# First image's scores in fp32 from buffers of later stages, second image's stacks loaded beside the first attention

### What does this kernel compute?

```python
x = x + _L0_conv_ref(_gn(x), w_qkv, w_out, b_out)    # attention: 4 heads of 32 rows
x = x + _L1_conv_ref(_gn(x), weight)                 # convolution of signs
x = x + _L2_conv_ref(_gn(x), weight1, weight2)       # ternary convolution
x = x + _L3_conv_ref(_gn(x), ...)                    # selective scan

def _L0_conv_ref(x, w_qkv, w_out, b_out):
    ...
    q = q * SCALE
    sim = jnp.einsum('bhdi,bhdj->bhij', q, k)
    attn = jax.nn.softmax(sim, axis=-1)
    out = jnp.einsum('bhij,bhdj->bhid', attn, v)
    ...
    out = jnp.einsum('oc,bchw->bohw', w_out, out) + b_out[None, :, None, None]
    return out
```

### What does the change do?

For the first image q and k stay in fp32 in SBUF: k in `xc`, q in `gate`, which phase G first writes later. A second set of weights, `w_turned`, has the columns of q and k turned by two heads, so that a unit's two score products read different groups of 32 rows. The first image's stores and stacks are gone, ScalarE's setup stands in one piece ahead of the copies of v, and the second image's stacks are loaded without a wait for the first attention.

```diff
 PACK = [
-    ("w_qkv", 3 * C), ("w_out", C), ...
+    ("w_qkv", 3 * C), ("w_turned", 2 * C), ("w_out", C), ...
...
+        q_sb = gate
+        k_sb = xc[:, 0, :]
...
+        projections = [("k", 0), ("q", 0, 0), ("k", 1), ("q", 0, 1), ("q", 1, 0), ("q", 1, 1), ("v", 0), ("v", 1)]
...
@@ SP
-            for m in range(2):
-                store_part(0, "k", m)
-            load_stacks(0, "k", range(0, 2))
-            store_part(0, "q", 0)
-            load_stacks(0, "k", range(2, 5))
-            store_part(0, "q", 1)
-            load_stacks(0, "k", range(5, 8))
-            load_stacks(0, "q", range(8))
-
             sp.wait_ge(act_ready, ACT_SETUP)
             sp.dma_start(x_ahead, x[1]).then_inc(x_in_loaded.sem, 16)
             store_parts(1)
 
-            sp.wait_ge(max_ready.sem, max_ready.at(0, UNITS - 1))
             for name in "kq":
                 load_stacks(1, name, range(8))
...
@@ ScalarE
-            for n, (step, _) in enumerate(act_prep):
-                prep_step(0, step)
-                if 4 <= n < 4 + ACT_SETUP:
-                    setup_step(n - 4)
...
+            for n, step in enumerate(projections):
+                m = step[-1]
+                if step == ("v", 0):
+                    for i in range(ACT_SETUP):
+                        setup_step(i)
+                act.wait_ge(first_pe.sem, first_pe.at(0, step))
+                cols = slice(m * HALF, (m + 1) * HALF)
+                if step[0] == "v":
+                    dst = v_t[:, 4 * m:4 * m + 4, :].rearrange("p c n -> p (c n)")
+                else:
+                    dst = k_sb[:, cols] if step[0] == "k" else q_sb[:, step[1], cols]
+                first_done(act.activation(dst, first_bank(n), ACT.Copy))
...
@@ TensorE, score
+                if s == 0 and is_first(j):
+                    pe.wait_ge(first_act.sem, first_act.at(0, ("v", 1)))
...
                 for m in range(2):
                     keys = slice(m * HALF, (m + 1) * HALF)
+                    if is_first(j):
+                        group = (h + 2 * m) % HEADS * DH
+                        last = pe.matmul(scores[s % 2][:, m, :], q_sb[group:group + DH, m, rows],
+                                         k_sb[group:group + DH, keys], start=True, stop=True)
+                        continue
                     pe.matmul(scores[s % 2][:, m, :], q_main[:, h, rows], k_main[:, h, keys], start=True, stop=False)
                     last = pe.matmul(scores[s % 2][:, m, :], q_rest[:, h, rows], k_rest[:, h, keys], start=False, stop=True)
...
@@ TensorE, start
-            for step, _ in pe_prep:
-                prep_step(0, step)
+            for n, step in enumerate(projections):
+                m = step[-1]
+                if n >= 2:
+                    pe.wait_ge(first_act.sem, first_act.at(0, projections[n - 2]))
...
+                    weights, turned_by = p("w_qkv"), step[:2] in (("q", 1), ("k", 1))
+                    if turned_by:
+                        weights = p("w_turned")
+                    w_at = "qk".index(step[0]) * C
+                    last = pe.matmul(first_bank(n), weights[:, w_at:w_at + C], xn[:, m * HALF:(m + 1) * HALF], start=True, stop=True)
+                first_done(last)
+            phases_ag(0, None)
             pe.wait_ge(dve_ready, DVE_SETUP)
-            phases_ag(0, None)
...
@@ VectorE
+            dve.tensor_scalar(p("w_turned")[:, 0:C], p("w_turned")[:, 0:C], SCALE, None, ALU.mult).then_inc(q_scaled, 1)
...
@@ pack_parameters
+    q, k, _ = np.split(a["L0_conv_w_qkv"].T, 3, 1)
+    cols["w_turned"] = np.concatenate([np.roll(q, 2 * DH, 1), np.roll(k, 2 * DH, 1)], 1)
```

More of the change, by code:

```diff
@@ L40 @@
 PACK = [
-    ("w_qkv", 3 * C), ("w_out", C), ("w_in", 2 * D_INNER), ("w_x", DHALVES * DBL_ROWS), ("w_dt", D_INNER),
+    ("w_qkv", 3 * C), ("w_turned", 2 * C), ("w_out", C), ("w_in", 2 * D_INNER), ("w_x", DHALVES * DBL_ROWS), ("w_dt", D_INNER),
     ("w_y", DHALVES * C), ("ident", C), ("group_mean", C), ("channel_mean", C), ("sum_states", 32),
@@ L200, in build @@
         halves = [(name, m) for name in "kq" for m in range(2)]
+        projections = [("k", 0), ("q", 0, 0), ("k", 1), ("q", 0, 1), ("q", 1, 0), ("q", 1, 1), ("v", 0), ("v", 1)]
+        first_act = steps("first_act", ["sum", "mean", "square", "log", "rstd", *projections])
+        first_pe = steps("first_pe", ["mean", "var", *projections])
+        first_dve = steps("first_dve", ["xn"])
         prep_act = steps("prep_act", ["sum", "mean", "square", "log", "rstd",
[L202 to L207, removed]
+                                      *[(part, *half) for half in halves for part in ("high", "mid")], ("v", 0), ("v", 1)], credit=-15)
+        prep_pe = steps("prep_pe", ["mean", "var", *halves, ("v", 0), ("v", 1)], credit=-8)
+        prep_dve = steps("prep_dve", ["xn", *[("left", *half) for half in halves]], credit=-5)
+        prep_pool = steps("prep_pool", [("low", *half) for half in halves], credit=-4)
+        parts_stored = [steps(f"parts_stored_{m}", "kq", 16, credit=-2) for m in range(2)]
+        stacked = steps("stacked", range(16), 16, credit=-16)
+        for counted in (prep_act, prep_pe, prep_dve, prep_pool, *parts_stored, stacked):
+            assert counted.credit == -len(counted.names)
         scores_ready = steps("scores_ready", range(UNITS))
@@ L288, in prep_bank, with first_bank @@
         def prep_bank(j, n=0):
-            return mix if is_second(j) or (is_first(j) and n % 2 == 1) else prep
+            return mix if is_second(j) else prep
+        def first_bank(n):
+            return mix if n % 2 == 1 else prep
         def prep_x(j):
@@ L385, in store_part @@
             def store_part(j, name, m):
-                if not is_first(j) and (name, m) == halves[0]:
+                if not is_second(j) and (name, m) == halves[0]:
                     sp.wait_ge(stacked.sem, stacked.at(j - 1, 15))
@@ L510, in phase_g @@
                 pool.tensor_tensor(u[:, 0, :], dt[:, 0, :], xc[:, 0, :], ALU.mult).then_inc(g_pool.sem, 1)
-            for j in range(2):
-                for half in halves:
-                    prep_step(j, ("low", *half))
+            for half in halves:
+                prep_step(1, ("low", *half))
             with pool.Fori(0, IMAGES - 2) as i:
@@ L566, in prep_step @@
                         act.wait_ge(parts_stored[m].sem, parts_stored[m].at(j, "k"))
-                    elif not is_first(j):
+                    elif not is_second(j):
                         act.wait_ge(parts_stored[m].sem, parts_stored[m].at(j - 1, "q"))
@@ L705, in phases_ag, with first_done @@
                         take_c(i, {C_SLOT: (0, 1), C_SLOT + 1: (2, 3)}.get(s, ()))
-            for n, (step, _) in enumerate(act_prep):
-                prep_step(0, step)
-                if 4 <= n < 4 + ACT_SETUP:
-                    setup_step(n - 4)
+            def first_done(ins):
+                ins.then_inc(first_act.sem, 1)
+            act.wait_ge(x_in_loaded.sem, x_in_loaded.at(0, "x"))
+            first_done(act.activation(xn, x_in[:, :], ACT.Copy, accum_out=a_small[:, 0:1]))
+            act.wait_ge(first_pe.sem, first_pe.at(0, "mean"))
+            first_done(act.activation(a_small[:, 1:2], prep[:, 0:1], ACT.Copy, scale=-1.0 / L))
+            act.wait_ge(first_act.sem, first_act.at(0, "mean"))
+            first_done(act.activation(xn, x_in[:, :], ACT.Square, bias=a_small[:, 1:2], accum_out=a_small[:, 2:3]))
+            act.wait_ge(first_pe.sem, first_pe.at(0, "var"))
+            first_done(act.activation(a_small[:, 3:4], prep[:, 1:2], ACT.Ln, scale=1.0 / L, bias=eps[:, 0:1]))
+            act.wait_ge(first_act.sem, first_act.at(0, "log"))
+            first_done(act.activation(a_small[:, 3:4], a_small[:, 3:4], ACT.Exp, scale=-0.5))
+            for n, step in enumerate(projections):
[10 more added lines that the diff above has]
+                first_done(act.activation(dst, first_bank(n), ACT.Copy))
             act.wait_ge(dve_ready, DVE_SETUP)
@@ L728, in _ @@
             pe.wait_ge(par_loaded, 16)
-            pe.wait_ge(q_scaled, 1)
+            pe.wait_ge(q_scaled, 2)
             def prep_step(j, step):
@@ L736, in prep_step @@
                 if step == "mean":
+                    if is_second(j):
+                        pe.wait_ge(first_act.sem, first_act.at(0, ("v", 1)))
                     if not isinstance(j, int):
@@ L750, in prep_step @@
                         pe.wait_ge(prep_dve.sem, prep_dve.at(j, "xn"))
-                    elif not is_first(j) or n >= 2:
-                        pe.wait_ge(prep_dve.sem, prep_dve.at(j, ("left", *halves[n - (2 if is_first(j) else 1)])))
+                    else:
+                        pe.wait_ge(prep_dve.sem, prep_dve.at(j, ("left", *halves[n - 1])))
                     name, m = step
@@ L774, in score @@
                 c, h = divmod(s, HEADS)
-                if s == 0:
+                if s == 0 and is_first(j):
```

(29 more changed lines are left out.)

### What does the profiler show before the change?

The page is one execution under the profiler, slowest core; times in us unless marked ns, Lnnn a source line. Parts: engine busy times, 40 slices in busy tenths (PEclk is TensorE's granted clock), DMA queues, the critical chain, the costliest instruction groups (busy, mean ns, idle before and its releaser), DMA issues. The chain is left out here.

```text
span 1068.5 us, 14242 instructions
## 1 busy us (share of the span) xinstructions
PE 795.7 (74%) x4792; PEld 370.2 (35%) x4792; DVE 821.7 (77%) x889; ACT 617.2 (58%) x981; POOL 383.3 (36%) x184
## 2 busy tenths in 40 slices
PE   3399948999667778898668778999757767636676
PEld 1167725655311214564411214655411212111111
DVE  1265526678899985697899995596899997789997
ACT  5199717778664534769754544768744443354442
POOL 2000000000388860000289870000176683038785
PEclk8599979999888899999888899999968789758888
DMA  6801160001720340000640170000540000063000
GB/s 239 188 28 35 38 141 1 2 2 41 279 96 30 92 96 22 2 1 1 256 158 30 43 145 20 1 2 1 202 192 1 0 0 20 0 252 141 1 0 20
DMA packets 28795, 75.30 MB, mean 70 GB/s; under 512 B 2736, under 2 KB 8880, under 8 KB 28464
## 3 DMA queue, kind: packets, MB, share of 16 engines
q1 hardware_dynamic: 28720, 74.35, 21.7%
HBM read 57.56 MB, written 16.78 MB: 70 GB/s over the span
## 5 line engine op out<-in xcount | busy, mean ns | idle before, releaser
L672 ACT ACTIVATE bank<-shared,minus_a 128x512 f32<-128x512 f32 x256 | 176.4, 691 | 197.0 <-DVE conv L1270 127.8
L948 PE MATMUL bank<-probs,par 128*32 128x512 f32 x512 | 229.0, 681 | 31.4 <-POOL probs L499 31.2
L499 POOL TENSOR_TENSOR probs<-conv,c_rep 128x1024 f32<-128x1024 f32 x84 | 197.9, 2359 | 104.3 <-DVE conv L1270 95.1
L1078 DVE TENSOR_REDUCE neg_max<-bank 128x1 f32<-128x1024 f32 x128 | 156.0, 1221 | 86.3 <-PE bank L790 85.6
L597 ACT ACTIVATE probs<-bank,neg_max 128x1024 f32<-128x1024 f32 x128 | 144.3, 1127 | 68.9 <-DVE neg_max L1078 66.9
L586 ACT ACTIVATE shared<-bank 128x512 f32<-128x512 f32 x256 | 139.3, 601 | 58.6 <-PE bank L808 58.1
L510 POOL TENSOR_TENSOR u<-dt,xc 128x1024 f32<-128x1024 f32 x4 | 10.8, 2695 | 438.7 <-DVE dt L1227 438.7
L808 PE MATMUL bank<-par,probs 128*128 128x128 f32 x1024 | 135.9, 276 | 10.0 <-ACT shared L586 9.6
L808 PEld LDWEIGHTS bank<-par,probs 128*128 128x128 f32 x1024 | 119.0, 142 | 40.9 <-ACT shared L586 9.7
L789 PE MATMUL bank<-shared 128*128 128x512 bf16 x256 | 99.7, 389 | 31.6 <-DMA shared<-parts_dram 26.6
L1243 DVE TENSOR_TENSOR t_buf<-shared,bank 128x1024 f32<-128x1024 f32 x96 | 114.9, 1197 | 3.7 <-DMA shared<-scan_dram 2.5
(11 more groups left out here) (154 smaller groups left out, 931.4 us busy)
## 6 DMA issues: line engine op xcount, KB each, us to landing
shared<-scan_dram SPq DMA_DIRECT2D x64, 512.0 KB, 7.6
shared<-parts_dram SPq DMA_DIRECT2D x64, 256.0 KB, 7.7
parts_dram<-bc_work SPq DMA_DIRECT2D x16, 384.0 KB, 2.6
scan_dram<-dt SPq DMA_DIRECT2D x8, 512.0 KB, 4.6
scan_dram<-u SPq DMA_DIRECT2D x8, 512.0 KB, 5.0
shared<-raw_dram SPq DMA_DIRECT2D x1, 3392.0 KB, 13.6
x_in<-x_dram SPq DMA_DIRECT2D x4, 512.0 KB, 6.3
out_dram<-u SPq DMA_DIRECT2D x4, 512.0 KB, 2.6
```

The lines of the kernel that those rows point to most:

```text
L499: pool.tensor_tensor(weighted[:, n % 3, :], states[n % 3], c_rep[:, q, :], ALU.mult).then_inc(weighted_ready.sem, 1)
L672: act.activation(decay[(2 * n + m) % 3], replica[:, hf, 0, t, m * HALF:(m + 1) * HALF], ACT.Exp, scale=minus_a[:, tile * QUADS + q:tile * ...
L948: last = pe.matmul(y_acc[m][t * 32:(t + 1) * 32, :], sum_states, weighted[:, n % 3, m * HALF:(m + 1) * HALF], start=False, stop=(q == QUAD ...
L1078: dve.tensor_reduce(neg_max[:, s:s + 1], flat(scores[s % 2]), AX.X, ALU.max, negate=True).then_inc(max_ready.sem, 1)
```

### How fast was the old version?

| | |
|---|---|
| median of 3 runs | 1069.95 us (1069.69 to 1071.86) |
| profiled execution, its own time | 1070.3 us |
| its span in the trace | 1068.5 us |
| TensorE busy | 795.7 us (74%) |
| VectorE busy | 821.7 us (77%) |
| ScalarE busy | 617.2 us (58%) |
| GpSimd busy | 383.3 us (36%) |
| mean granted TensorE clock | 0.886 of full speed |

### What happened to the run time?

The edit saved 1.2% of the run time.

| | before | after |
|---|---|---|
| median | 1070.6 us (4 runs) | 1057.93 us (4 runs, 1057.58 to 1060.06) |
| ratio, 95% interval | | 0.988 (0.986 to 0.9899) |
| profiled execution, its span | 1070.3 us, 1068.5 us | 1058.24 us, 1056.4 us |
| TensorE busy | 795.7 us (74%) | 809.5 us (77%) |
| VectorE busy | 821.7 us (77%) | 818.8 us (78%) |

The account below looks back on a forecast made before the run. Two stretches were taken to end on a transfer (first scores, second image), with ScalarE and TensorE together carrying the first attention between. 1070 - 19.3 - 9.5 + 4 = 1045 us, range 1037 to 1057.

Parts of the forecast that it names:

- First scores at 27.3 instead of 46.6 us, minus 19.3: Kernel start: without cutting, storing and stacking the first image, first scores come at 27.3 us, saving 19.3 us.
- The six projections: Kernel start: the projections that stay, about 0.9 us each, copied as they come, from 13.2 to about 19.4 us.
- The added cost of the units, plus 4: First attention: two fp32 32-row score products replace four bf16 ones; 0.1 to 0.2 us a unit, plus 4 in 32 units.
- The second image's stacks, minus 9.5: Second attention's start: stacks load during the first attention, first row maximum at 143.4 instead of 152.9 us, minus 9.5.

### Why was the prediction wrong?

The change takes 12.7 us off the time where 25 were forecast, because the first attention became 16 us longer and not 4: 87.3 to 103.3 us from its first exponential to its last result. That is the main cause, and it has two parts. With TensorE kept at work by products that nobody reads, ahead of the first scores and between the second and third unit, the clock stayed at 1.00, the attention took 93.8 us and the kernel 1048.4: 9.5 us were the clock. With scores of four bf16 products of 128 rows, as many as in the old form, it took 87.6 us and the kernel 1041.0: the other 6.2 us are the form of the units.

- **First scores at 27.3 instead of 46.6 us, minus 19.3.** Nearly right, by two errors against each other. They came at 28.1 and the first exponential 18.2 us earlier than before. The six projections were put at 0.9 us each, but the kernel before already shows three of them (six records) in 4.61 us, and here the first copies start 1.7 and 1.6 us apart (14.97, 16.68, 18.28) and only then 0.9; the clock column reads 1.00 all the while, so why the first ones take twice the time stays open. ScalarE's setup began at 21.5 us instead of 19.4, but took 5.6 us instead of 6.5.
- **The added cost of the units, plus 4. This step failed.** The mechanism was named, the size was not. The two row groups overlap fully: with both products in one group the way from scores to transposes took 1.91 us instead of 1.06. But 0.2 us stand between 32-row products and transposes, and 0.15 us more after them, so TensorE's part of a unit went from 1.74 to 2.08 us, and with the sums over the keys on top TensorE alone sets the pace: busy 10.00 of 10 us, while ScalarE waits. Four units took 10.5 us instead of 9.8, so a unit lost 0.2 us, where plus 4 in 32 units is a little over 0.1. The Trainium skill, "TensorEngine Tiling (Array Packing)", Key Properties, says that changing the tiling mode drains TensorE; the trace agrees, with 0.35 us for the two changes of a unit, and none of it where the same fp32 products had 128 rows (1.72 and 0.87 us).
- **The clock was not in the sum at all.** Without a reason given, it was taken to cost nothing new. A low clock at the first scores is not new: before, they start at 0.50 too, and it is gone within 4 us. New is that it stays. In the changed kernel TensorE is idle from 22.8 to 28.1 us while ScalarE does its setup in one piece, the clock falls at about 25 us, and it stays at 0.50 until 55, although TensorE is busy 10.00 us of 10. It goes with the few rows of the scores: with fp32 products of 128 rows it rose 6 us after the first scores, with bf16 ones of 128 rows 3 us after; with bf16 products of 32 rows it stayed down until the sum over keys at 47 us had begun, and with fp32 ones of 32 rows in one group, which run one after the other for 3.7 us at a time, until the sum at 62.5. What part the transposes between the scores have in it stays open: with 128 rows the clock was up before the first transpose in every run. The Trainium skill, "TensorE: Matmul & The Clock Gate", What's actually happening, says that activity releases the throttle, and that the clock is set by how busy TensorE has been. The trace agrees that the clock falls with idle time and comes back with work; by busy time alone it does not agree, as a TensorE without a pause was at half its clock for over 20 us.
- **The second image's stacks, minus 9.5.** Right to the tenth: from the sum over x_res to the next row maximum it was 15.7 us before and 6.2 after. With the loads made late again the kernel took 1069.3 us (median of 10, from 1064.7 to 1072.9), 11.4 more. That there was more to gain was missed: before, TensorE idled through the wait and began the second attention at 0.50, and by the time the second x_res is complete the lead has grown from 11.7 to 14.5 us.
- **What that lead lost later.** In the profiled execution 2.1 us went again in the third image's place in the loop: the clock reads 0.52 and 0.63 at 390 to 394 us, where it read 1.00 before. The kernel with TensorE kept at work loses 1.6 us there, the one with late stacks none. That it depends on where the idle time falls was not tested. By the third x_res another 0.3 us is gone (639.61 us before, 627.44 after).

The sum by the two traces is then minus 18.2, plus 16.0, minus 9.5, minus 2.8, plus 2.1 and 0.3: minus 12.1, and the spans are 12.1 apart.

### What carries over to other kernels?

When TensorE has idle time just ahead of a stretch that it bounds, put the clock in the sum: read its column in the windows, and ask whether the products that follow will bring it up again. The 128-row products of the kernel before did so within 4 us, after 16 us of idle time; the 32-row products did not for over 20 us, after 5. Eight unread products of 128 rows in idle time gave back 9.6 of 1058 us; filling only one of the two gaps, or shorter idle time ahead of the first scores, was not tried. Products of few rows in turn with full ones cost 0.35 us for each pair of changes, which matters once the engine is within that of being the limit.

### What did the runs show of the hardware that was not expected?

- TensorE at 10.00 of 10 us busy, half of it transposes of 128 rows, stayed at 1.2 GHz from 33 to 55 us while its scores were products of 32 rows, fp32; with bf16 ones to about 49 us. It rose in both during the first sum over keys, 32 products of 128 rows and 32 columns, and so it did with 32-row fp32 products that don't lie side by side, at 64 us. The same stream never fell from 2.4 GHz once it was there.
- Two fp32 products of 512 columns in different groups of 32 rows took 1.06 us until the next transposes, in one group 1.91 us: the overlap is whole. Two of 128 rows took 1.72, so each passage from 32-row products to transposes cost 0.2 us, and each back 0.15.
- Loading 16 stacks of 256 KB beside the attention, at up to 241 GB/s, left its length alone: 103.3 us with, 103.2 without.
